# Attention scores on four row groups and four shared banks, layer 1's transposed as well, in a two-layer graph kernel

## The diff under test

q and k are kept in fp32 (`q0T`, `k0T`, `q1T`, `k1T`), with no low parts and no stacks. A score matmul contracts the 32 channels of one head from the partitions where they already lie, four heads in turn on four groups of rows, each into its own bank `SC[q]`. The four banks serve layer 0's scores, layer 1's scores, the transposed scores of layer 1, and the products x1, q1 and k1. A unit is now one head and all 256 nodes. In layer 1 the scores are formed once for the maximum and the sum (exp in place in the bank), then again as k times q, so that they come out transposed; ahead of that an fp32r matmul of ones with the transposed negative maxima (`shiftT`, high and low part) fills each bank, and the scores are added to it. ScalarE's exp of that bank gives `PT1`, which VectorE multiplies by the masks. The orders of all engines are new.

```diff
 "ACT": (order)
-X1/3 o0/1 S1.2/2 F1.0/3 F1.1/3 S1.3/2 N0/1 S1.4/2 S1.5/2 S1.6/2 k0/0 F1.2/3 q0/0 F1.3/3 S1.7/2 S0.0/0 x1/1
-...
+S1.3/2 H1.0/2 S0.3/1 T0.2/1 T1.0/2 T1.1/2 T1.2/2 T1.3/2 T0.3/1 o0.0/1 S0.4/1 V1/3 S0.5/1 T0.4/1 S0.6/1
+T0.5/1 S0.7/1 T0.6/1 T0.7/1 S1.4/2 o0.1/1 S1.5/2 X1/3 S1.6/2 F1.0/3 H1.1/2 N0/1 S1.7/2 F1.1/3 k0/0 T1.4/2
+T1.5/2 T1.6/2 q0/0 T1.7/2 F1.2/3 S0.0/0 x1/1 v0/0 S0.1/0 T0.0/0 F1.3/3 k1/1 q1/1 S0.2/0 T0.1/0 S1.0/1 S1.1/1
+S1.2/1
 "PE": (order)
+A0.0/1 A1.1.2/3 A1.1.3/3 Z1/3 T0.4/1 v1.0/2 T0.5/1 W1/3 T0.6/1 S1.1/2 T0.7/1 v1.1/2 A0.1/1 X1/3 o0/1 v1.2/2
+F1.0/3 v1.3/2 H1.1/2 N0/1 F1.1/3 k0/0 L0.0/1 T1.1/2 q0/0 L0.1/1 F1.2/3 R0.0/0 A1.0.0/2 A1.0.1/2 A1.0.2/2
+A1.0.3/2 v0/0 x1/1 F1.3/3 T0.0/0 k1/1 q1/1 T0.1/0 F2.0/3 S1.0/1 F2.1/3 F2.2/3 H1.0/1 F2.3/3 T0.2/0 T1.0/1
+T0.3/0 A1.1.0/2 A1.1.1/2 R0.1/0
...
-        S0, G0, T0, O0 = bank("S0"), bank("G0"), bank("T0"), bank("O0")
-        S1, G1, T1, O1 = bank("S1"), bank("G1"), bank("T1"), bank("O1")
+        S0, T0, G0, O1 = bank("S0"), bank("T0"), bank("G0"), bank("O1")
+        SC = [bank(f"SC{q}") for q in range(Q)]
...
 # ScalarE
-                for k in range(2):
-                    h = Q * c + q + k
-                    last = nc.scalar.activation(P1[:, u % 2, k, :], two([S1, G1][u % 2])[:, k, :], ACT.Exp,
-                                                bias=nb1[:, u, k:k + 1],
-                                                accum_out=sum1[:, t, h:h + 1])
+                for t in range(T):
+                    scores = two(SC[q])[:, t, :]
+                    last = nc.scalar.activation(scores, scores, ACT.Exp, bias=nb1[:, t, u:u + 1],
+                                                accum_out=sum1[:, t, u:u + 1])
                 last.then_inc(exp1_ready, 1)
+            def H1(n, c):
+                act.wait_ge(shiftT_psum, n * C + c + 1)
+                nc.scalar.copy(shiftT[:, 0, :], SC[0][:, 0:T * P]).then_inc(shiftT_ready, 1)
+            def T1_(n, u):
+                act.wait_ge(scoresT1, n * U + u + 1)
+                if u >= Q or later(n):
+                    act.wait_ge(A1_ready, n * U + u - Q + 1)
+                nc.scalar.activation(PT1[:, u % Q, :, :], two(SC[u % Q]), ACT.Exp).then_inc(PT1_ready, 1)
 # VectorE: the stages q0, k0, q1, k1 (low parts) go
+            def H1(n, c):
+                heads = nb1[:, :, Q * c:Q * c + Q]
+                ...
+                nc.vector.tensor_copy(shift[:, :, 0:P:DH].bitcast(F32R), heads).then_inc(shift_set, 1)
+                dve.wait_ge(shift_set, n * C + c + 1)
+                nc.vector.tensor_tensor(shift[:, :, 1:P:DH], heads, shift[:, :, 0:P:DH], ALU.subtract)\
+                    .then_inc(shift_ready, 1)
-                nc.vector.tensor_tensor(A1[:, :, q:q + 2, t, :], probs, mask, ALU.mult).then_inc(A1_ready, 1)
+                probs = PT1[:, q, :, :].rearrange("p (r j) i -> p r j i", r=1).to_broadcast([P, R, T, N])
+                nc.vector.tensor_tensor(A1[:, :, q, :, :], probs, M1[:, :, :, :], ALU.mult).then_inc(A1_ready, 1)
 # TensorE
+            def tiled(c, lhs, rhs, start, scores_done):
+                for t in range(T):
+                    for q in range(Q):
+                        rows = slice(DH * q, DH * q + DH)
+                        last = mm(two(SC[q])[:, t, :], lhs[rows, c, P * t:P * t + P], rhs[rows, c, :], start,
+                                  start or t == T - 1)
+                        if t == T - 1:
+                            last.then_inc(scores_done, 1)
+            def R0(n, c):
+                ...
+                tiled(c, q0T, k0T, True, scores0)
+            def S1_(n, c):
+                ...
+                tiled(c, q1T, k1T, True, scores1)
+            def H1(n, c):
+                pe.wait_ge(shift_ready, n * C + c + 1)
+                pe.wait_ge(exp1_ready, n * U + Q * c + 1)
+                for t in range(T):
+                    last = nc.tensor.transpose(SC[0][:, P * t:P * t + P], shift[:, t, :], ident[:, :])
+                last.then_inc(shiftT_psum, 1)
+            def T1_(n, c):
+                pe.wait_ge(shiftT_ready, n * C + c + 1)
+                pe.wait_ge(exp1_ready, n * U + Q * c + Q)
+                ...
+                for q in range(Q):
+                    rows = slice(DH * q, DH * q + DH)
+                    mm(two(SC[q]), ones[rows, :], shiftT[rows, :, :].to_broadcast([DH, T, T * P]), True, False)
+                tiled(c, k1T, q1T, False, scoresT1)
```

More of the change, by code:

```diff
@@ L81 @@
-R0.3/0 q1/1 Y1/3
+R0.5/1 S0.5/1 R0.6/1 W1/3 S0.6/1 R0.7/1 S0.7/1 v1.0/2 r1/3 S1.4/2 S1.5/2 X1/3 v1.1/2 S1.6/2 O0/1 v1.2/2
+S1.7/2 N0/1 H1.1/2 T1.0/2 T1.1/2 v1.3/2 T1.2/2 m0/0 T1.3/2 F0/1 V1/2 R0.0/0 S0.0/0 Y0/1 R0.1/0 R0.2/0 T1.4/2
+S0.1/0 x1/1 T1.5/2 S0.2/0 R0.3/0 T1.6/2 S1.0/1 S1.1/1 S1.2/1 S1.3/1 H1.0/1 S0.3/0 T1.7/2 r2/3 m1/1 Y1/3
+R0.4/0 S0.4/0
 """,
     "ACT": """
-X1/3 o0/1 S1.2/2 F1.0/3 F1.1/3 S1.3/2 N0/1 S1.4/2 S1.5/2 S1.6/2 k0/0 F1.2/3 q0/0 F1.3/3 S1.7/2 S0.0/0 x1/1
-S0.1/0 T0.0/0 v0/0 q1/1 T0.1/0 S0.2/0 V1/2 k1/1 T0.2/0 S0.3/0 S0.4/0 T0.3/0 S0.5/0 T0.4/0 T0.5/0 S0.6/0
@@ L143, in graph_layers_kernel @@
         xTf = sb("xTf", [P, C, N])
-        qh0, ql0, kh0, kl0 = (sb(a, [P, C, N], F32R) for a in ("qh0", "ql0", "kh0", "kl0"))
-        Qs0, Ks0 = (sb(a, [ST, Q, C, N], F32R) for a in ("Qs0", "Ks0"))
+        q0T, k0T = (sb(a, [P, C, N]) for a in ("q0T", "k0T"))
         V0 = sb("V0", [P, T, D])
-        P0 = sb("P0", [P, 2, 2, N + 1])
+        P0 = sb("P0", [P, Q, T, N + 1])
         PT0 = sb("PT0", [P, Q, T, N])
@@ L158, in graph_layers_kernel @@
         xh1, xl1 = (sb(a, [P, C, N], F32R) for a in ("xh1", "xl1"))
-        M1 = sb("M1", [P, T, R, T * P], BF16)
-        qh1, ql1, kh1, kl1 = (sb(a, [P, C, N], F32R) for a in ("qh1", "ql1", "kh1", "kl1"))
-        Qs1, Ks1 = (sb(a, [ST, Q, N], F32R) for a in ("Qs1", "Ks1"))
+        M1 = sb("M1", [P, R, T, N], BF16)
+        q1T, k1T = (sb(a, [P, C, N]) for a in ("q1T", "k1T"))
         V1 = sb("V1", [P, R, T, D])
-        P1 = sb("P1", [P, 2, 2, N])
-        A1 = sb("A1", [P, R, Q, T, T * P])
-        nb1 = sb("nb1", [P, U, 2])
+        PT1 = sb("PT1", [P, Q, T, N])
+        A1 = sb("A1", [P, R, Q, T, N])
+        nb1 = sb("nb1", [P, T, H])
+        shift = sb("shift", [P, T, P])
+        shiftT = sb("shiftT", [P, 1, T * P], F32R)
+        ones = sb("ones", [P, P], F32R)
         sum1 = sb("sum1", [P, T, H])
@@ L206, in graph_layers_kernel @@
         q0_psum, q0_ready, k0_psum, k0_ready = sem("q0_psum"), sem("q0_ready"), sem("k0_psum"), sem("k0_ready")
-        qh0_ready, kh0_ready, qh1_ready, kh1_ready = (sem(a + "_ready") for a in ("qh0", "kh0", "qh1", "kh1"))
-        q0_stacked, k0_stacked, q1_stacked, k1_stacked = ([sem(f"{a}_stacked_{half}") for half in range(2)]
-                                                          for a in ("q0", "k0", "q1", "k1"))
         v0_psum, v0_ready = sem("v0_psum"), sem("v0_ready")
@@ L225, in graph_layers_kernel @@
         scores1, bias1_ready, exp1_ready = sem("scores1"), sem("bias1_ready"), sem("exp1_ready")
-        pT1_psum, A1_ready, av1_psum = sem("pT1_psum"), sem("A1_ready"), sem("av1_psum")
+        shift_begun, shift_set, shift_ready = sem("shift_begun"), sem("shift_set"), sem("shift_ready")
+        one_set, ones_ready = sem("one_set"), sem("ones_ready")
+        shiftT_psum, shiftT_ready = sem("shiftT_psum"), sem("shiftT_ready")
+        scoresT1, PT1_ready, A1_ready, av1_psum = sem("scoresT1"), sem("PT1_ready"), sem("A1_ready"), sem("av1_psum")
         oT1_ready, rinv1_ready, rsp1_ready = sem("oT1_ready"), sem("rinv1_ready"), sem("rsp1_ready")
         rT1_psum, at1_ready = sem("rT1_psum"), sem("at1_ready")
-        first1_used, second1_used = sem("first1_used"), sem("second1_used")
         wo1_psum, r1_ready, n1_ready, n1g_ready = sem("wo1_psum"), sem("r1_ready"), sem("n1_ready"), sem("n1g_ready")
@@ L287, in load_x @@
                 sp.dma_start(xb[:, :, :], graph(x_v, n)).then_inc(x_loaded, 16)
+                if not later(n):
+                    for dst, src, loaded in late:
+                        sp.dma_start(dst, src).then_inc(loaded, 16)
             def load_adj(n):
@@ L310, in load_adjT @@
                 sp.dma_start(adjT_in[:, :, :], graph(adjT_v, n)).then_inc(adjT_loaded, 16)
[L312 to L359, removed]
             def Y1(n):
@@ L378, in _ @@
             pool.wait_ge(half_ready, 1)
-            nc.gpsimd.memset(minus_half[:, :], -0.5).then_inc(second1_used, 1)
-            pool.wait_ge(second1_used, 1)
+            nc.gpsimd.memset(shift[:, :, :], 0.0).then_inc(shift_begun, 1)
+            nc.gpsimd.memset(h0[:, 0, 0:P], 1.0).then_inc(one_set, 1)
             def vec(name):
@@ L453, in _ @@
                 act.dma_start(dst, src, allow_slow_non_contiguous=True).then_inc(cols_loaded, 16)
+            act.wait_ge(one_set, 1)
+            nc.scalar.copy(ones[:, :], h0[:, 0, 0:P]).then_inc(ones_ready, 1)
             def q0(n):
                 act.wait_ge(q0_psum, n + 1)
```

(190 more changed lines are left out.)

52 lines of the change are left out of this document (9 added, 43 removed).

## What the kernel has to compute

```python
# layer 0
q, k, v = heads(x @ Wq), heads(x @ Wk), heads(x @ Wv)
e = einsum('whqd,whkd->whqk', q, k); e = where(e >= 0, e, 0.2 * e)
attn = softmax(where(adj > 0, e, NEG))
h = attn @ v
x = layernorm(concat([layernorm(h), x]) @ Wffn.T) + x
# layer 1
scores = (x @ Wq + bq) @ (x @ Wk + bk).T / sqrt(32); attn = softmax(scores)
out = sum over r in 0..3 of (attn * (adj == r)) @ (x @ Wv[r] + bv[r])
x = layernorm(x + out @ Wo + bo)
x = layernorm(x + gelu(x @ W1 + b1) @ W2 + b2)
```

## Where the time went without the edit

| | us |
|---|---|
| median of 3 runs (lowest, highest) | 3971.41 (3968.05, 3971.71) |
| profiled execution, its own time | 3968.86 |
| its span | 3967.1 |
| TensorE matmuls busy | 3757.3 (95%), 27904 instructions |
| TensorE weight loads busy | 2959.5 (75%) |
| VectorE busy | 3438.0 (87%), 7747 instructions |
| ScalarE busy | 2275.3 (57%), 6275 instructions |
| GpSimd busy | 900.3 (23%) |

### Profiler output for the unedited kernel

One profiled execution on the slowest core, in us unless ns is written; L12 is line 12 of the kernel. 1 busy time (PEld: TensorE's weight loads), 2 busy tenths in 40 slices (PEclk: granted clock), 3 DMA queues, 4 the chain that ended last, 5 costly groups with the idle time before them and its releaser, 6 DMA issues. The chain is left out here.

```text
span 3967.1 us, 85152 instructions
## 1 busy us (share of the span) xinstructions
PE 3757.3 (95%) x27904; PEld 2959.5 (75%) x27904; DVE 3438.0 (87%) x7747; ACT 2275.3 (57%) x6275; POOL 900.3 (23%) x777
## 2 busy tenths in 40 slices
PE   5899999999999999999999999999999999999997
PEld 3677777777777777777777777777777777777775
DVE  3798898988988988988988988988988889889884
ACT  3455655655655656656556656556556556556552
POOL 0122222222222222222222222222222222222221
PEclk6999999999999999999999999999999999999999
DMA  4232332333323323323323323323323333333220
GB/s 122 75 87 71 79 86 73 79 79 78 81 72 83 84 69 82 86 67 82 88 67 81 87 67 81 87 70 79 87 71 79 82 76 80 75 81 83 70 68 25
DMA packets 310049, 309.46 MB, mean 78 GB/s; under 512 B 58368, under 2 KB 260608, under 8 KB 310016
## 3 DMA queue, kind: packets, MB, share of 16 engines
q1 hardware_dynamic: 307344, 309.03, 30.4%
q10 hardware_dynamic: 2672, 0.01, 0.0%
HBM read 90.71 MB, written 16.78 MB: 27 GB/s over the span
## 5 line engine op out<-in xcount | busy, mean ns | idle before, releaser
L713 DVE TENSOR_TENSOR A<-T,M 128x2048 f32<-128x2048 f32 x512 | 1170.8, 2287 | 69.2 <-PE T L838 35.7
L474 ACT ACTIVATE P<-P 128x256 f32<-128x256 f32 x1024 | 515.3, 508 | 445.1 <-DVE P L641 444.9
L838 PE MATMUL T<-ident,P 128*128 128x128 f32 x4096 | 631.1, 277 | 57.0 <-DVE A L713 42.7
L838 PEld LDWEIGHTS T<-ident,P 128*128 128x128 f32 x4096 | 477.5, 141 | 160.8 <-issue 109.4
L762 PE MATMUL G<-w_sb,gT 128*128 128x256 f32 x2048 | 489.8, 382 | 16.3 <-ACT gT L560 16.3
L762 PE MATMUL G<-at,w_sb 128*128 128x256 f32 x2048 | 494.4, 384 | 4.9 <-ACT gT L560 3.8
L762 PE MATMUL O<-A,V 128*32 128x256 f32 x8192 | 497.1, 384 | 0.7 <-DVE A L713 0.7
L390 POOL TENSOR_TENSOR rs_b<-ve_b,minus_half 128x2 f32<-128x2 f32 x128 | 112.6, 880 | 1530.5 <-DVE ve_b L583 1530.5
L762 PEld LDWEIGHTS G<-at,w_sb 128*128 128x128 f32 x2048 | 380.6, 191 | 80.2 <-issue 25.9
L762 PE MATMUL S<-Ks,Qs 96*128 96x256 f32 x1536 | 381.5, 330 | 44.8 <-DMA Qs<-qh 18.6
L762 PEld LDWEIGHTS G<-w_sb,gT 128*128 128x128 f32 x2048 | 369.6, 190 | 70.0 <-ACT gT L560 29.5
(11 more groups left out here) (121 smaller groups left out, 7048.0 us busy)
## 6 DMA issues: line engine op xcount, KB each, us to landing
Ks<-kh SPq DMA_DIRECT2D x1024, 64.0 KB, 2.0
Qs<-qh SPq DMA_DIRECT2D x1024, 64.0 KB, 2.0
Ks<-kl SPq DMA_DIRECT2D x512, 64.0 KB, 2.0
Qs<-ql SPq DMA_DIRECT2D x512, 64.0 KB, 2.0
xT<-in_xT SPq DMA_DIRECT2D x64, 256.0 KB, 4.2
adj_in<-in_adj SPq DMA_DIRECT2D x64, 256.0 KB, 4.4
xTf<-in_xT SPq DMA_DIRECT2D x64, 256.0 KB, 2.9
adjT_in<-in_adjT SPq DMA_DIRECT2D x64, 256.0 KB, 3.1
```

The lines of the kernel that those rows point to most:

```text
L474: last = nc.scalar.activation(pb[:, k, 0:N], pb[:, k, 0:N], ACT.Exp, bias=pb[:, k, N:N + 1], scale=-1.0, accum_out=sum0[:, t, h:h + 1])
L713: nc.vector.tensor_tensor(A1[:, :, q:q + 2, t, :], probs, mask, ALU.mult).then_inc(A1_ready, 1)
L838: last = nc.tensor.transpose(bank_[:, at:at + P], probs[:, k, P * j:P * j + P], ident[:, :])
```

## Measured

New time over old: 1.0226, so slower.

The changed kernel took 4060.27 us (median; 4058.23 to 4063.17), the kernel before 3970.13 us beside it: a ratio of 1.0226, 95% interval 1.0214 to 1.0238. It is slower by 90 us.

A forecast was written before the change was run, and what follows sets the result against it. TensorE was taken to bound the kernel: 58.7 us per graph, less 9.2, plus 4.4, 0.8 and 0.5, about 55.2; with 4.3 us idle, 59.5 per graph, 3810 us in all, range 3660 to 4020.

The forecast's parts named there:

- TensorE bounds the kernel: Kernel before: TensorE busy 3757.3 of 3967.1 us, 58.7 of 62.0 us per graph; VectorE 53.7, ScalarE 35.6.
- TensorE's own time: TensorE's busy time per graph after the change: about 55.2 us, from 58.7.
- a set of four score matmuls on four row groups: Added on TensorE: 48 matmuls of 32 rows in twelve sets, overlapping, 0.28 to 0.45 us each, 4.4 us per graph.
- four narrow matmuls on column groups: Existing TensorE matmuls taken as the price basis: 64 in 3.66 us, or 0.23 us for four.
- the wider weights: Each row group brings 128 columns of weights instead of 32, so a set was priced at 0.28 to 0.45 us.
- the matmuls and transposes taken out: Stacked score matmul pairs, some 5.4 us, and layer 1's probability transposes, 3.5 to 4.0 us: about 9.2 us off TensorE.
- the wide matmuls with the maximum: Added on TensorE in layer 1: 0.8 us per graph.
- the transposes of the shift: Added on TensorE in layer 1: 0.5 us per graph.
- TensorE's idle time: Allowed to grow from 3.3 to 4.3 us per graph, as both layers' scores pass through the same four banks.
- VectorE, put at 51.5 us: VectorE per graph: loses four subtractions, near 3 us, gains some 0.8 us.
- ScalarE, put at 46.5 us: ScalarE per graph: eight added exponentials near 0.6 us each and four more table loads of 1.28 us.
- The way to the other side: Bank chain with table loads costs 8.5 us idle, not 4.3: 63.7 us per graph, about 4080 us; slower had chance 0.22.

The follow-up runs named there:

- removing the wait for the shift alone: The changed kernel with GpSimd's stages in the new order alone, VectorE's order kept: 3957.95 us, ratio 0.9970 to the kernel before.
- removing the wait for x alone: The changed kernel with the small elementwise product ahead of the mask multiplication on VectorE, GpSimd's order kept: 4033.90 us, ratio 1.0164.

## Review

### Why the prediction was wrong

The forecast was 3810 us, faster, within 3660 to 4020; the kernel took 4060.27 us, 2.3% slower than before.

The main cause of the slowdown: in the changed kernel VectorE and GpSimd hold each other up in two places on which TensorE waits, 2.4 us for the shift of layer 1's scores and 1.9 us for the output x of layer 0, in every turn, the 61.42 us from one graph to the next. With only GpSimd's stages put in another order and two VectorE stages swapped, the same work took 3802.25 us instead of 4060.27, and the two waits shrank to 0.34 us together. With GpSimd's elementwise work cut to one column of 256, which leaves most of that arithmetic out, the changed kernel took 3703.65 us and the kernel before 3896.72. About 28 of the 90 us come from nine turns in which TensorE's clock fell to half behind these waits.

Point by point:

- **That TensorE bounds the kernel** held. Its two waits come back in the turn almost one for one: 61.42 us less 2.43 and 1.92, plus the 0.5 us that stays, is 57.6 us, and the turn with the new orders is 57.77.
- **TensorE's own time, put at 55.2 us per graph, was 57.9 us** (3704.0 over 64). This is the larger of the two misses, 2.7 us per graph or 170 us in all. Two thirds of it is one term: a set of four score matmuls on four row groups was put at 0.37 us (0.28 to 0.45) and took 0.48 to 0.54 us. Twelve sets cost 6.2 us, not 4.4.

  The failed step is how that price was drawn. It was scaled up from four narrow matmuls on column groups at 0.23 us, which came from dividing a row of 64 records by 64 matmuls; an fp32 matmul leaves two records and the kernel issues 32 matmuls there, so four of them take 0.45 us. That the row groups would overlap was right, and they do so nearly as well as the column groups: four full matmuls one after another take 1.72 us.

  The forecast raised the price for the wider weights. Against the 0.45 us of the column groups that can be 0.03 to 0.09 us per set. A weight load of 32 columns lasts 110 ns, one of 128 columns 190, and with 32 rows and 128 columns it is still 184 to 185. The Trainium skill, "TensorE: Matmul & The Clock Gate", section "LDWEIGHTS (loading the stationary operand)", says that the load's time goes with the columns and not with the rows. These rows agree on the rows of the array; a quarter of the columns saves less than half. That the loads make this difference was not isolated by a run.

  The other terms, by starts over five turns from about 1500 us of each kernel: the matmuls and transposes taken out held TensorE for 9.7 us per turn (put at 9.2), the wide matmuls with the maximum hold it for 0.7 (0.8) and the transposes of the shift for 0.5 (0.5), and the work that did not change holds it for about 1 us more than before, short waits between groups included. The turns at a lower clock add 0.4 us per graph.
- **TensorE's idle time, put at 4.3 us per graph, was 5.6 us** (355 us over 64), 1.3 us or 80 us in all. It was a guess at how the shared banks would chain, and that is the second failed step: the waits came from VectorE and GpSimd, and GpSimd is in no term of the forecast. The banks were not it: with the banks and TensorE's order kept and only GpSimd's and VectorE's orders changed it is 1.8 us (3799.7 less 3681.9, over 64).
- **VectorE, put at 51.5 us, was busy for 55.2 us.** The count of its work was right: with GpSimd's work cut in both kernels it went from 52.3 to 50.1 us, down by the 2.2 us of the forecast. What failed is that the mask multiplication was carried over at the same price because it has the same shape. It moved its first operand from PSUM to SBUF, and the diff shows that. Beside it GpSimd's x takes 3.14 us, where it ran in 1.27 us beside the one that reads PSUM. In the kernel before the same cut of GpSimd frees 91 us of VectorE, in the changed one 328. With VectorE's order changed so that x starts first, x takes 1.54 us and the mask multiplication 3.35 instead of 2.28.
- **ScalarE, put at 46.5 us, was 45.0 us**, eight table loads included; the terms named in the forecast add up to 45.5. The loads cost the end nothing: with exp in place of gelu and no table loads the turn stayed at 61.42 us and the kernel took 4080.21 us.
- **The way to the other side** named 4080 us by 8.5 us of idle time from the chain through the banks with the table loads inside. The size of the outcome was near, the mechanism was not: neither banks nor table loads did it.

That the reordered kernel lands at 3802.25 us, beside the forecast of 3810, does not make the forecast's sum right: there TensorE is busy for 57.5 us, not 55.2, and idle for 1.8, not 4.3, two errors that cancel.

Two things stay open. The source of the mask multiplication was not changed by itself, so how much of the mutual blocking comes from that operand, and how much from the new neighbourhood of stages, is not divided; the wait on the shift came mostly from the normalisation and the cast meeting GpSimd's four operations, and the normalisation was already slowed in the kernel before (834 ns instead of 405). And why a wait of 1.9 or 2.4 us costs the clock in most turns of one order and in few of another was not settled.

### What to carry to other kernels

When a change moves an operand of a VectorE instruction from PSUM to SBUF, or shifts VectorE's stages against GpSimd's, look at what GpSimd runs in the same microseconds: blocked time hides inside an instruction's length, so compare the length of one shape at two places, as 0.17 and 1.23 us for the same cast. If TensorE waits on such a step, reorder GpSimd's off-path work before judging the change: here that was worth 258 us, nearly three times the loss. Before dividing a row's time by its count, compare the count with the kernel's loops: here an fp32 matmul leaves two records, and a price taken per record came out at half.

### What the runs showed of the hardware

- One wait per turn can cost nearly twice its length: behind a wait of 1.93 us TensorE ran for 3.4 us at 1.2 GHz (granted clock 0.50), behind one of 2.41 us for 3.1 us (0.51). With no wait above 0.34 us (both orders changed) the granted clock was 1.00 in every steady turn, and so it was in the kernel before, where the longest steady wait was 0.8 us. So removing the wait for the shift alone gave 102 us, removing the wait for x alone 26, removing both 258.
- The same waits do not cost it in every turn. With both of them, most of the 63 turns took 61.4 us at full clock and nine were longer, up to 64.8 us with the clock at 0.50 behind both waits; with the 1.93 us wait alone two of three turns lost 1.7 us.
- Four fp32 matmuls of 32 rows, 128 weight columns and 256 columns on four row groups took 0.48 to 0.54 us, four of 32 weight columns on column groups 0.45 us, and four full ones one after another 1.72 us.
- An instruction of VectorE or GpSimd that the other one holds up is recorded as longer, not as late: GpSimd's addition took 3.14 us instead of 1.27 when the mask multiplication had started first, and the multiplication 3.35 instead of 2.28 us when the addition had.
- A table load of 1.28 us eight times per turn cost nothing in this kernel, on an engine 71% busy.
